# z stored in halves, one predicated copy per pick, a new order of the layers, and eleven tables looked up by one-hot matmuls

## The edit

N_ONEHOT goes from 10 to 11, so that 15 features are gathered (60 gathers). A 28th column of cols, a copy of the dense one, lets each pick of z be one copy and one predicated copy; z has 14 slots, of which some meet zero rows of the weight. z is stored and loaded in two halves of each tile. In SCHEDULE tile 2's layers stand among and behind tile 3's grams, and tile 1's behind tile 2's grams. The first table's one-hots are all built on VectorE and handed over row by row, the ids row is loaded from the SP queue, and the warming matmuls are 4 and 3 for 5 and 5.

```diff
@@ -18,7 +18,8 @@
...
 NF = 27
-SLOTS = (NF - 1) // 2
+NC = NF + 1
+SLOTS = NC // 2
 NPAIR = NF * SLOTS
@@ -33,7 +34,7 @@
...
         1250, 1000, 1000, 12500, 12500, 1250, 1250, 12500, 1250, 1000, 1000, 1250]
-N_ONEHOT = 10
+N_ONEHOT = 11
 SPLIT = N_ONEHOT - 2
@@ -43,8 +44,8 @@
...
 KH = KMAX // 2
-WARM = 5
-WARM_ON = 5
+WARM = 4
+WARM_ON = 3
 WARM_END = 14
@@ -53,14 +54,14 @@
...
 SCHEDULE = """
-    onehot onehot dense onehot group onehot group onehot group onehot group onehot onehot
-    group group front back group front
-    gram gram gram back gram gram group gram back gram gram back
-    gram gram gram gram group mlpd gram gram gram gram group
-    mlpz mlpz group mlpz mlpz mlp2 mlp2 mlp2 mlp2 group mlpd mlp3
-    gram gram gram mlpz gram gram mlpz gram mlpz gram gram mlpz group mlp2 mlp2 mlp2 mlp2 mlp3 mlpd group
-    mlpz mlpz mlpz mlpz group mlp2 mlp2 group
-    gram mlp2 gram gram mlp2 gram gram mlp3 gram gram gram mlpd
+    onehot onehot dense onehot group onehot group onehot group onehot group onehot group
+    onehot group onehot group front back group front
+    gram gram gram back gram gram gram back gram gram back group
+    gram gram gram gram group mlpd gram gram gram gram group group
+    gram mlpz gram mlpz gram mlpz gram mlpz gram mlp2 gram mlp2 gram mlp2 gram mlp2 group mlpd mlp3
+    mlpz mlpz group mlpz mlpz mlp2 mlp2 mlp2 mlp2 group mlpd mlp3 group
+    gram gram gram mlpz gram gram mlpz gram gram mlpz gram
+    mlpz mlp2 mlp2 mlp2 mlp2 mlp3 mlpd
     mlpz mlpz mlpz mlpz mlp2 mlp2 mlp2 mlp2 mlp3
@@ -133,8 +133,8 @@
...
         distance = sb("distance", [TR, 2, TILES * P])
-        z = sb("z", [P, 2, SLOTS, QG])
-        zt = sb("zt", [P, 2, QUADS, ZC, QG])
+        z = sb("z", [P, 2, HALVES, SLOTS, GH])
+        zt = sb("zt", [P, 2, HALVES, QUADS, ZC, GH])
         w1z_sb = sb("w1z_sb", [P, ZC, H1])
@@ -285,14 +286,15 @@
...
             for t in range(TILES):
-                sp.wait_ge(s_z, HALVES * (t + 1))
-
-                sp.dma_start(z_dram[t], z[:, t % 2]).then_inc(s_store[t % 2], 16)
-                sp.wait_ge(s_store[t % 2], 16 * (t // 2 + 1))
-                if t >= 2:
-                    sp.wait_ge(s_h1m, 2 * (t - 1))
-                sp.dma_start(zt[0:ZP, t % 2].rearrange("p q c g -> p q (c g)"), pair_rows(t)
-                             ).then_inc(s_zt[t % 2], 16)
+                for half in range(HALVES):
+                    sp.wait_ge(s_z, HALVES * t + half + 1)
+
+                    sp.dma_start(z_dram[t, half], z[:, t % 2, half]).then_inc(s_store[t % 2], 16)
+                    sp.wait_ge(s_store[t % 2], 32 * (t // 2) + 16 * (half + 1))
+                    if t >= 2 and half == 0:
+                        sp.wait_ge(s_h1m, 2 * (t - 1))
+                    sp.dma_start(zt[0:ZP, t % 2, half].rearrange("p q c g -> p q (c g)"), pair_rows(t, half)
+                                 ).then_inc(s_zt[t % 2], 16)
             sp.wait_ge(s_y, TILES)
@@ -322,13 +324,16 @@
...
                 rows = range(half * (k // 2), (half + 1) * (k // 2))
-                pe.wait_ge(s_oh, 2 * j + half + 1)
-                for some in (rows[:-1], rows[-1:]):
-                    if some == rows[-1:]:
-                        pe.wait_ge(s_oha, j + 1)
+                if j:
+                    pe.wait_ge(s_oh, 2 * (j - 1) + half + 1)
+                for some in (rows[:-1], rows[-1:]) if j else (rows,):
+                    if j and some == rows[-1:]:
+                        pe.wait_ge(s_oha, j)
                     for part in (table_hi, table_lo):
...
                         for row in some:
+                            if j == 0 and part is table_hi:
+                                pe.wait_ge(s_oh0, row + 1)
                             last = nc.tensor.matmul(
@@ -404,12 +409,11 @@
...
                             pe.wait_ge(s_z, HALVES * (t - 1) + half + 1)
-                    for g in range(GS * sub, GS * (sub + 1)):
+                    for g in range(GS * sub - GH * half, GS * (sub + 1) - GH * half):
                         for q in range(QUADS):
-                            x = cols[:, :, t * P + QG * q + g]
-                            h = g - GH * half
+                            at = t * P + (QUADS * half + q) * GH + g
                             last = nc.tensor.matmul(
-                                gram[half][32 * q:32 * q + NF, NF * h:NF * (h + 1)], x, x,
+                                gram[half][32 * q:32 * q + NF, NC * g:NC * (g + 1)], cols[:, 0:NF, at], cols[:, :, at],
                                 start=True, stop=True, tile_position=(0, 32 * q))
@@ -432,18 +436,18 @@
...
                                 nc.tensor.matmul(ring[0][:, :], warm[:, 0:P], warm[:, :], start=True, stop=True)
-                        pe.wait_ge(s_zt[t % 2], 16 * (t // 2 + 1))
+                        pe.wait_ge(s_zt[t % 2], 32 * (t // 2 + 1))
                     o = h1_ps[m // 2][:, (m % 2) * P:(m % 2 + 1) * P]
...
                         last = nc.tensor.matmul(o, w1z_sb[0:k, c, m * P:(m + 1) * P],
-                                                zt[0:k, t % 2, :, c, :], start=False,
+                                                zt[0:k, t % 2, :, :, c, :], start=False,
                                                 stop=(c == ZC - 1), skip_group_check=True)
...
                 elif s[0] == "mlp2":
-                    _, t, c = s
-                    if c == 0:
+                    _, t, part = s
+                    if part == 0:
                         if t:
@@ -517,9 +524,8 @@
...
             first_hi(0)
+            first_hi(1)
             act.wait_ge(s_const, 16)
-            share(0)
-            first_hi(1)
             n = 0
@@ -530,6 +536,8 @@
...
                         act.wait_ge(*filled(n))
+                        if moves[n][0] == "dense":
+                            nc.scalar.activation(cols[:, NF, 0:TILES * P], column_in(n), ACT.Copy)
                         nc.scalar.activation(column_out(n), column_in(n), ACT.Copy).then_inc(s_act, 1)
@@ -538,7 +546,7 @@
...
                                          ACT.Relu).then_inc(s_h1, 1)
-                elif s[0] == "mlp2" and s[2] == N1 - 1:
+                elif s[0] == "mlp2" and s[2] == 3:
                     t = s[1]
@@ -576,17 +586,17 @@
...
                         dve.wait_ge(s_ohused, h - OHB + 1)
-                    for c in range(k // 2 - 1):
+                    for c in range(k // 2 - 1 if j else k // 2):
                         row = half * (k // 2) + c
...
                             onehot[:, h % OHB, c, :], ids_near[:, j % TB, :], float(row), None, ALU.is_equal)
-                    last.then_inc(s_oh, 1)
+                        if j == 0:
+                            last.then_inc(s_oh0, 1)
+                    if j:
+                        last.then_inc(s_oh, 1)
                     split(j, half)
...
             prepare(0)
-            for half in range(HALVES):
-                last = nc.vector.memset(gram[half][:, :], 0.0)
-            last.then_inc(s_clear, 1)
             n = 0
@@ -599,19 +609,15 @@
...
                     if t >= 2:
-                        dve.wait_ge(s_store[t % 2], 16 * (t // 2))
+                        dve.wait_ge(s_store[t % 2], 32 * (t // 2))
                     dve.wait_ge(s_gram, HALVES * t + half + 1)
-                    g = gram[half][:, 0:GH * NF].rearrange("p (g j) -> p j g", j=NF)
-                    o = z[:, t % 2, :, GH * half:GH * (half + 1)]
-                    far, last = (const_sb[:, c:c + SLOTS].bitcast(i32).unsqueeze(2).to_broadcast([P, SLOTS, GH])
-                                 for c in (C_FAR, C_LAST))
+                    g = gram[half][:, 0:GH * NC].rearrange("p (g j) -> p j g", j=NC)
+                    o = z[:, t % 2, half]
+                    far = const_sb[:, C_FAR:C_END].bitcast(i32).unsqueeze(2).to_broadcast([P, SLOTS, GH])
 
...
                     dve.wait_ge(s_near, HALVES * t + half + 1)
-                    nc.vector.copy_predicated(o, far, g[:, SLOTS:2 * SLOTS, :]).then_inc(s_far, 1)
-                    dve.wait_ge(s_far, HALVES * t + half + 1)
-                    nc.vector.copy_predicated(o, last, g[:, NF - 1:NF, :].to_broadcast([P, SLOTS, GH])
-                                              ).then_inc(s_z, 1)
+                    nc.vector.copy_predicated(o, far, g[:, SLOTS:NC, :]).then_inc(s_z, 1)
                 elif s[0] == "mlpz" and s[2] == N1 - 1:
...
```

More of the change, by code:

```diff
@@ L75 @@
 C_FAR = C_NEG + KMAX
-C_LAST = C_FAR + SLOTS
-C_END = C_LAST + SLOTS
+C_END = C_FAR + SLOTS
 def partner(k, i):
-    if i == k:
-        return NF - 1
-    return k if k < i <= k + SLOTS else k + SLOTS
+    if i % SLOTS == k:
+        return k if i > k else k + SLOTS
+    return k + SLOTS * ((i >= SLOTS) ^ (i % SLOTS > k))
 def build(nc, dense, ids, ids_rows, tables, consts, pick, w1z, w1d, b1, w2, b2, w3, z_dram, out):
@@ L97, in build @@
         of = {"dense": (), "group": divmod(n, len(GROUPS)), "gram": divmod(n, SUBS), "front": (SPLIT + n,),
```

(55 more changed lines are left out.)

## The program it belongs to

```python
e = jnp.stack([tbl_0[ids[:, 0]], ..., tbl_25[ids[:, 25]]], axis=1)
combined = jnp.concatenate([dense_features[:, None, :], e], axis=1)      # 512 x 27 x 128
interactions = jnp.einsum('bfd,bgd->bfg', combined, combined)
iu, ju = jnp.triu_indices(27, k=1)
z = interactions[:, iu, ju]                                             # 512 x 351
h = jnp.concatenate([z, r_dense_features], axis=1)
h = jnp.maximum(h @ W_top1 + b_top1, 0.0)                               # 479 -> 512
h = jnp.maximum(h @ W_top2 + b_top2, 0.0)                               # 512 -> 256
y = h @ W_top3                                                          # 256 -> 1
```

## Where the time went without the edit

| what | before |
|---|---|
| time, median of 3 runs (lowest to highest) | 183.75 us (182.53 to 184.01) |
| time of the profiled execution | 180.81 us |
| its span in the trace | 179.0 us |
| TensorE matmuls, busy | 115.4 us (64%) |
| VectorE, ScalarE, GpSimd, busy | 53.9, 54.6, 62.7 us |
| mean granted TensorE clock | 0.808 of full speed |
| gathers (line 305) | 64, of 977 ns on average |
| chain of waits: TensorE | 49% of the span |
| chain of waits: another core or an unknown queue | 31% |
| gram matmuls (line 411) | 1024, 18.1 us busy |
| one of the three picks of z (line 613), in the chain | 0.39 us |

### Profiler output for the unedited kernel

One profiled execution on the slowest core, in us unless ns is written; L12 is line 12 of the kernel. 1 busy time (PEld: TensorE's weight loads), 2 busy tenths in 40 slices (PEclk: granted clock), 3 DMA queues, 4 the chain that ended last, 5 costly groups with the idle time before them and its releaser, 6 DMA issues.

```text
span 179.0 us, 3577 instructions
## 1 busy us (share of the span) xinstructions
PE 115.4 (64%) x1533; PEld 90.9 (51%) x1534; DVE 53.9 (30%) x130; ACT 54.6 (31%) x84; POOL 62.7 (35%) x68
## 2 busy tenths in 40 slices
PE   5999904922100000007449999989999999986974
PEld 1577704510000000005216777979999998975574
DVE  4697107000000000017019878902431132002201
ACT  3988119000000014300019999802123002320000
POOL 3778777777777777777000000000000000000000
PEclk9999975575555555555855899999999999999999
DMA  5998521821211121122700740000113002000110
GB/s 141 247 220 206 163 60 44 225 58 55 60 44 59 44 59 55 48 59 52 253 31 2 230 144 0 0 4 4 55 43 88 4 7 88 0 4 4 55 36 0
DMA packets 7967, 13.20 MB, mean 74 GB/s; under 512 B 4006, under 2 KB 5158, under 8 KB 7952
## 3 DMA queue, kind: packets, MB, share of 16 engines
q1 hardware_dynamic: 5718, 8.65, 16.9%
q0 software_dynamic: 2048, 4.20, 8.6%
q10 hardware_dynamic: 186, 0.13, 0.3%
HBM read 12.12 MB, written 0.85 MB: 72 GB/s over the span
## 4 chain that ended last, share of the span: by engine, by line
PE 49%; another core or an unknown queue 31%; issue 5%; DMA 5%; DVE 4%; ACT 3%; DVEq 0%; ACTq 0%
PE ring L332 11%; PE gram L411 10%; PE h_ps L332 9%; PE h_ps L439 6%; PE h_ps L457 3%; PE ring L389 3%; DMA zt<-z_dram 3%; PE h_ps L318 2%; DMA z_dram<-z 2%; DVE onehot L581 2%; PE ring L347 1%; PE ring L353 1%; PE h_ps L427 1%; ACT cols L533 1%
## 5 line engine op out<-in xcount | busy, mean ns | idle before, releaser
L305 POOL DMA_INDIRECT emb<-tbl,ids_sb x64 | 62.5, 977 | 21.7 <-issue 19.2
L332 PE MATMUL h_ps<-onehot,table_hi 125*128 125x512 f32 (+1 forms) x42 | 12.9, 396 | 31.6 <-DVE onehot L581 30.1
L581 DVE TENSOR_SCALAR onehot<-ids_near 125x512 fp32r<-125x512 f32 x62 | 22.9, 425 | 13.6 <-ACT ids_near L484 10.9
L332 PE MATMUL ring<-onehot,table_hi 125*128 125x512 f32 (+1 forms) x58 | 20.8, 448 | 8.2 <-DVE onehot L581 6.5
L332 PEld LDWEIGHTS h_ps<-onehot,table_hi 125*128 125x128 f32 x42 | 8.0, 214 | 34.5 <-issue 33.5
L533 ACT ACTIVATE cols<-ring 128x512 f32<-128x512 f32 (+1 forms) x16 | 9.1, 568 | 46.3 <-remote 26.1
L332 PE MATMUL ring<-onehot,table_lo 125*128 125x512 f32 (+1 forms) x58 | 19.1, 418 | 1.9 <-issue 1.7
L411 PE MATMUL gram<-cols 128*27 128x27 f32 x1024 | 18.1, 228 | 2.7 <-issue 1.4
L411 PEld LDWEIGHTS gram<-cols 128*27 128x27 f32 x1024 | 16.1, 150 | 4.8 <-issue 1.9
L332 PEld LDWEIGHTS ring<-onehot,table_hi 125*128 125x128 f32 x58 | 12.5, 236 | 11.2 <-issue 8.7
L598 DVE COPY cols<-ring 128x512 f32<-128x512 f32 x3 | 2.1, 687 | 49.4 <-remote 48.7
(11 more groups left out here) (41 smaller groups left out, 92.4 us busy)
## 6 DMA issues: line engine op xcount, KB each, us to landing
table<-tbl SPq DMA_DIRECT2D x8, 448.0 KB
emb<-tbl,ids_sb POOLq DMA_INDIRECT x64
z_dram<-z SPq DMA_DIRECT2D x4, 208.0 KB, 1.9
w1z_sb<-w1z SPq DMA_DIRECT2D x1, 702.0 KB
zt<-z_dram SPq DMA_DIRECT2D x4, 175.5 KB
table<-tbl SPq DMA_DIRECT2D x1, 560.0 KB
w_sb<-w SPq DMA_DIRECT2D x1, 512.0 KB
table<-tbl SPq DMA_DIRECT2D x2, 224.0 KB
```

The source lines that it names most:

```text
L305: nc.gpsimd.indirect_dma_start(emb[:, t, n, :], None, tables[f], bass.IndirectOffsetOnAxis(ap=ids_sb[:, t, f:f + 1], axis=0),).then_inc(s_ ...
L332: last = nc.tensor.matmul(o, part[:, j % 2, row, :], onehot[:, (2 * j + half) % OHB, row - rows[0], some_ids], start=(row == 0 and part is ...
L581: last = nc.vector.tensor_scalar(onehot[:, h % OHB, c, :], ids_near[:, j % TB, :], float(row), None, ALU.is_equal)
```

## Timing with the edit

Run time went down by 2.7%.

The kernel after takes 178.69 us (median of 18 runs, 174.84 to 183.06), the kernel before 181.83 us beside it (18 runs, 179.09 to 185.46). The ratio is 0.9725 with a 95% interval of 0.9652 to 0.9799. That ratio leaves out runs taken as disturbed, which here keeps only two of the kernel after (174.84 and 176.0), while the two medians give 0.983. The 18 runs of each kernel overlap (the lowest of the kernel before is 179.09); what may spread them is said behind the table of the experiments.

What follows compares the result with a forecast made beforehand. Before 80 us it took late instructions during GpSimd's gathers as the bound, behind the release TensorE. 183.75 - 5.0 (gathers) + 4.6 (table) + 0.7 (grams) - 2.0 (moved layers) - 0.4 (pick) = 181.6 us, range 172 to 188.

Steps and rivals of the forecast that it cites:

- The release comes earlier by 5.0 us: End of the wait on GpSimd's gathers: taking out four gathers of 0.96 + 0.31 us brings it 5.0 us earlier.
- Instructions arrive late while the gathers run: Before 80 us: VectorE and ScalarE idle because their instructions come late during GpSimd's gathers; no size of its own.
- The eleventh table: Behind the release, where TensorE is the limit: one more table costs some 4.6 us.
- The tail: Grams to the end: +0.7 for the grams, -2.0 for moved layers, -0.4 for a dropped pick; -1.7 us in all.
- wider grams: Gram matmuls, 18.1 us by the page: 28 columns for 27 add about 0.7 us.
- moving tile 2's layers among and behind tile 3's grams: At the end: tile 2's layers fill TensorE's wait before tile 3's first layer, saving 2.0 us.
- a pick: The pick that is dropped, counted with the end of the kernel: saves 0.4 us.
- The way to the other side: Release stays at 80 us, eleventh table paid in full: about 186.6 us; slower by over 1% was given 0.28.

## Afterwards

### Why the prediction was right about the direction, and where it missed

The main cause: while GpSimd gathers, VectorE and ScalarE learn late of what TensorE has done, and the change makes four gathers fewer, so this stall ends 5.4 us earlier. I call its end the release: the signals that piled up come out together, and the table eviction that ScalarE starts on one of them stands at 93.39 us in the kernel before and at 88.01 us in the kernel after. From the release to the first gram the kernel after takes 3.9 us more, as an eleventh table is looked up, and from the first gram to the end 1.6 us less.

That the gathers set the release is shown by leaving them out and adding them. With four gathers left out of the kernel before and nothing else changed, the time fell from 180.69 to 174.22 us; with four gathers that nobody reads added to the kernel after it rose to 183.91 us, 1.02 of before; without the 15 gathers of tile 3 the kernel after took 158.63 us. That the signals are late is shown by the trace's records of semaphore updates: in the kernel before, transposes that end at 22.64 us update their semaphore at 79.95, and VectorE, which waits for it, starts at 79.97.

How the net gain divides is less certain. In the traced pair the exchange of four gathers for a table gives 1.4 us (5.38 less 3.94) and the part behind the first gram 1.6. But the rest of the change with ten tables and 64 gathers took 177.56 us, 0.983 of before by the medians, just as the whole change does. Its traced execution had one table more begun ahead of the release. Whether the exchange pays in the time stays open.

The forecast was 181.6 us from 183.75, 1.2% less, and 178.69 us was measured, 1.7% less than before by the medians and 2.75% by the ratio of 0.9725. The range of 172 to 188 us holds it. Of the 2.9 us between forecast and measurement 1.9 lie in the kernel before, whose 18 runs have a median of 181.83 us where the first three had 183.75. Step by step:

- "The release comes earlier by 5.0 us", four gathers of 1.27 us: 5.38 us in the traces. But the forecast put the release at VectorE's first copy of a gathered group, at 79.97 us in the kernel before, and in the kernel after that copy came later, at 82.22. The release that follows the gathers is the one at 93.39, at the end of a second slow stretch (TensorE idle 1.5 to 1.7 us before each matmul at 88 to 91 us) that the forecast didn't use. The size was right, for a later event than the one named.
- "Instructions arrive late while the gathers run": this reading failed. At the waits above, VectorE and ScalarE start within 0.03 us of the update that they wait for, so what is late is TensorE's signal, not their instructions. TensorE's own slowing is no missing instruction block either, as far as the queue of the refills shows.
```profile
q8 instruction: 1, 0.02, 3.2%
```

  In the kernel after there is none before 80 us; the first lies between 80 and 95 us:

```profile
q14 instruction: 2, 0.02, 0.4%
q8 instruction: 1, 0.02, 0.4%
```

  With the refill or without it, TensorE slows down at 34 to 35 us.
- The eleventh table, forecast at 4.6 us: 3.94 between release and first gram. One reason shows in the timelines. The first full table behind the release took 5.84 us in the kernel before (95.70 to 101.54) and 3.98 us in the kernel after (91.07 to 95.05). In the kernel before TensorE's clock was still at its lower level (1.2 GHz, granted 0.50 from 95.7 to 99 us) when it began, after the gaps of the slow stretch; in the kernel after the table ahead of it had run without gaps from 84.0 us on, and the granted clock is 1.00 (2.4 GHz) from 90.7 us to the first gram, where the kernel before has 0.91 from 95.7 us.
- The tail, forecast at +0.7 for wider grams, -2.0 for moving tile 2's layers among and behind tile 3's grams and -0.4 for a pick, -1.7 in all: -1.56 measured, but not from these terms, so that the sum came near is luck. The move of tile 2's layers is the step that failed: with it put back alone, first gram to end took 57.39 us for 57.36. It saves 2.05 us ahead of the last gram and loses 2.02 behind it, where tile 3's first layer now stands behind tile 2's layers and the warming matmuls. The forecast saw that the warming matmuls stay behind the layers, and still gave the move 2.0 us. The grams cost 18.3 us for 18.1, not 0.7 more. What is left is in the rest of the tail: the five traced kernels with z in halves and one predicated copy took 57.1 to 57.6 us there, the two with the old z 58.9 and 59.3. How that splits into the dropped pick, the halves and an idle gap of 1.37 us ahead of the last grams of the kernel before wasn't tried.
- The way to the other side, a release that stays at 80 us with the table paid in full (186.6 us), was half true: VectorE's first copy did not come earlier. It didn't decide, as the second slow stretch behind it went.

### What to carry to other kernels

When engines idle beside a long run of gathers on GpSimd and no engine or load is named as their releaser, look for the work they wait for in the records of its maker: if it is long done, the signal is late, and the end of the gathers is the time to count from. Here a gather then cost about its length on the critical path (four of them 5.2 and 6.5 us, 15 of them 20.1 us, one every 1.25 us) although GpSimd looked off it, and it mattered how much other work was begun before the release. A matmul meant to fill a wait should be looked at again when real work is put into that wait: the warming matmuls (2.97 us) were left, and moving a layer into the wait gained nothing. The kernel without them was not tried.

### What the runs showed of the hardware that was not expected

What sets the moment at which it begins, and with it the tables that are begun before, stays open; nor do these runs tell whether the profiler's records have a part in it.
